# A second buffer for the G blocks, a halved W3 load and finer waits in the projection stages of a post-norm attention layer

**Trace summary.** How to read it: one execution, slowest core, us unless ns; L and a number is a source line. 1 busy time by engine, 2 the same in 40 slices (tenths; PEclk the granted TensorE clock), 3 DMA queues, 4 the chain that set the end, 5 groups by cost and what they waited for, 6 DMA issues and landing times.

```text
span 2637.0 us, 34207 instructions; the slowest of 8 cores (2628.1 to 2637.0 us)
## 1 busy us (share of the span) xinstructions
PE 2563.0 (97%) x12692; PEld 1178.4 (45%) x12692; DVE 1287.7 (49%) x2695; ACT 548.8 (21%) x657; POOL 67.4 (3%) x118
## 2 busy tenths in 40 slices
PE   6989999999999999999989999999999999999996
PEld 2444444444444444444434444444444444444442
DVE  1311335555555555555542122555555555555555
ACT  0022122222222222222212111222222222222221
POOL 3000000000000000000010000000000000000000
PEclk9989999999999999999989999999999999999998
DMA  9941132333333333332276102223323233333321
GB/s 162 150 136 64 64 73 64 72 77 72 73 72 75 82 82 82 73 72 73 71 159 127 48 33 69 68 73 74 75 72 72 72 78 82 84 78 73 72 68 56
DMA packets 321202, 212.49 MB, mean 81 GB/s; under 512 B 269200, under 2 KB 285584, under 8 KB 320528
## 3 DMA queue, kind: packets, MB, share of 16 engines
q1 hardware_dynamic: 285936, 147.39, 23.7%
q0 software_dynamic: 26656, 46.14, 9.6%
q10 hardware_dynamic: 8448, 16.78, 1.7%
HBM read 113.82 MB, written 54.53 MB: 64 GB/s over the span
## 4 chain that ended last, share of the span: by engine, by line
PE 95%; DMA 2%; DVE 2%; ACT 1%; issue 1%; POOL 0%; DVEq 0%; ACTq 0%; SPq 0%; POOLq 0%
PE psO L315 34%; PE psS L306 33%; PE psS L272 8%; PE psS L285 8%; PE psO L337 8%; PE ps L257 2%; PE psT L325 1%; DMA VP<-w 1%; DMA gts<-GT 1%; PE ps L292 0%; ACT Pb L701 0%; DVE x L499 0%; ACT GT L672 0%; DVE scor L445 0%; POOL VP L151 0%
## 5 line engine op out<-in xcount | busy, mean ns | idle before, releaser
L315 PE MATMUL psO<-VP,PT 128*128 128x512 bf16 x4096 | 899.1, 380 | 8.8 <-DVE x L499 8.8
L306 PE MATMUL psS<-XT,qtt 128*128 128x512 bf16 x4096 | 903.9, 379 | 2.4 <-DVE csb L439 1.2
L315 PEld LDWEIGHTS psO<-VP,PT 128*128 128x128 bf16 x4096 | 401.8, 98 | 495.9 <-issue 15.8
L306 PEld LDWEIGHTS psS<-XT,qtt 128*128 128x128 bf16 x4096 | 398.1, 98 | 472.1 <-issue 3.4
L445 DVE TENSOR_SCALAR_CACHE_REDUCE scor<-psS,csb 128x1024 f32<-128x1024 f32 x256 | 327.8, 1282 | 301.6 <-PE psS L306 290.2
L701 ACT ACTIVATE Pb<-scor,stats 128x4096 bf16<-128x4096 f32 x64 | 237.4, 3709 | 518.3 <-DVE stats L458 518.3
L532 DVE SCALAR_TENSOR_TENSOR attn<-psO,stats,r2b 128x512 f32<-128x512 f32 x128 | 96.2, 751 | 434.4 <-PE psO L315 434.4
L285 PE MATMUL psS<-XT,Mb 128*128 128x512 bf16 x1024 | 232.4, 388 | 13.0 <-ACT GT L672 12.5
L337 PE MATMUL psO<-wqT,aqT 128*128 128x512 fp8e4 x1024 | 233.0, 381 | 6.2 <-ACT aqT L709 6.2
L272 PE MATMUL psS<-W,XT 128*128 128x512 bf16 x1024 | 226.3, 382 | 3.2 <-DVE VP L427 3.1
L427 DVE TENSOR_TENSOR VP<-psS,b4b 128x512 bf16<-128x512 f32 x128 | 88.4, 692 | 247.5 <-PE psS L272 247.4
(11 more groups left out here) (76 smaller groups left out, 845.9 us busy)
## 6 DMA issues: line engine op xcount, KB each, us to landing
r2b<-xt SPq DMA_DIRECT2D x64, 512.0 KB, 4.3
out<-x SPq DMA_DIRECT2D x64, 512.0 KB, 4.3
XT<-xf POOLq DMA_DIRECT2D x16, 1024.0 KB, 47.6
gts<-GT ACTq DMA_DIRECT2D x16, 1024.0 KB, 4.3
qtt<-gts POOLq DMA_DIRECT2D x64, 256.0 KB, 3.0
x<-wt SPq DMA_DIRECT2D x16, 512.0 KB, 4.3
VP<-w3t POOLq DMA_DIRECT2D x8, 256.0 KB, 15.4
VP<-w POOLq DMA_DIRECT2D x8, 256.0 KB, 16.9
```

What stands on the lines that cost most here:

```text
L306: mm = e.matmul(psS[:, j % 4, :], qtt[:, i % 2, c, :], XT[:, c, j * TBW:(j + 1) * TBW], start=(c == 0), stop=(c == 7))
L315: mm = e.matmul(psO[:, h, :], PT[:, t, :], VP[:, t, h * TBW:(h + 1) * TBW], start=(t == 0), stop=(t == LAST), skip_group_check=True)
```

**Old kernel.**

| | before |
|---|---|
| median of 3 runs | 2637.75 us (2632.6 to 2704.13) |
| profiled execution: own time / span of its slowest core | 2638.58 / 2637.0 us |
| spans of the 8 cores | 2628.1 to 2637.0 us |
| TensorE busy | 2563.0 us, 97% |
| VectorE / ScalarE busy | 49% / 21% |
| chain that ended last: TensorE / DMA / VectorE / ScalarE | 95% / 2% / 2% / 1% |
| 16 DMA engines, first 118 us | busy nearly all the time |

**Reference program.**

```python
def attn(x, W1, b1, W2, b2, W3, b3, W4, b4):          # x: (16, 4096, 1024) f32
    Q, K, V = x @ W1 + b1, x @ W2 + b2, x @ W3 + b3
    p = softmax(einsum('bse,bte->bst', Q, K) / sqrt(1024))
    return einsum('bst,bte->bse', p, V) @ W4 + b4

def ffn(x, weight):                                    # ternary weights, 8-bit activations
    w_scale = mean(abs(weight)) + 1e-8
    w_q = clip(round(weight / w_scale), -1, 1)
    a_scale = max(abs(x), axis=-1) + 1e-8
    z = round(clip(x / a_scale * 127, -128, 127))
    return (z @ w_q.T) * (w_scale * a_scale / 127)

x = layernorm(x + attn(x, ...))
x = layernorm(x + ffn(x, weight))
```

**Patch.**

- W3 is loaded as two column halves: first the left half of each of its eight row blocks together with the block of W4, then the eight right halves, with semaphores of their own. The loads of x and of W1 and W2 come behind them as before.
- In `fuse`, and in the bias products behind it, TensorE waits for the copy of each bank instead of for all copies of a pass; the first pass of M takes its first row of banks in the order 1, 2, 3, 0.
- The G blocks alternate between two buffers, GT0 and GT1, with a store semaphore each. GT1 shares space with tiles of the attention loop, so VectorE waits once a batch, before its first score copy, for the stores out of GT1. The tile `attn` moves to the pool of the loop.
- ScalarE starts the G copies once `gb` is there; the wait for the last bias scalar moves on TensorE behind the first G block.

```diff
+            for k in range(8):
+                e.dma_start(out=W3T[:, k, 0:TBW], in_=w3t[k * 128:(k + 1) * 128, 0:TBW]
+                            ).then_inc(ld_wp[k], 16)
+                e.dma_start(out=W4S[:, k, :], in_=w4[k * 128:(k + 1) * 128, :]
+                            ).then_inc(ld_wp[k], 16)
+            for k in range(8):
+                e.dma_start(out=W3T[:, k, TBW:D], in_=w3t[k * 128:(k + 1) * 128, TBW:D]
+                            ).then_inc(ld_w3b[k], 16)
-            pair(W3T, W4S, w3t, w4)
...
             def fuse(l, r, first):
                 for p in range(2):
-                    if first == 0 and p == 1:
-                        e.wait_ge(v_w, 4)
-                        e.wait_ge(a_w, 4)
-                    elif first and p == 0:
-                        e.wait_ge(v_b, 2)
-                        e.wait_ge(v_v, kv(0, 3, 7))
-                    elif p == 1:
-                        e.wait_ge(v_w, 12)
-                        e.wait_ge(a_w, 12)
                     for k in range(8):
                         if p == 0:
                             e.wait_ge(ld_wp[k], 64 if first else 32)
-                        for eb in range(4):
+                        elif first == 0:
+                            e.wait_ge(ld_w3b[k], 16)
+                        for eb in ((1, 2, 3, 0) if first and p == 0 and k == 0 else range(4)):
+                            if k == 0 and p == 1:
+                                e.wait_ge(v_w, 8 * first + eb + 1)
+                                e.wait_ge(a_w, 8 * first + eb + 1)
+                            elif k == 0 and first and eb == 1:
+                                e.wait_ge(v_b, 2)
+                            elif k == 0 and first and eb == 0:
+                                e.wait_ge(v_v, kv(0, 3, 7))
...
+                if b == 0 and k == 0:          # in gproj, before its column products
+                    e.wait_ge(v_b, 4)
...
             e.wait_ge(v_const, 1)              # bias product with W4
-            e.wait_ge(v_w, 8)
-            e.wait_ge(a_w, 8)
+            e.wait_ge(v_w, 6)
+            e.wait_ge(a_w, 6)
...
+            e.wait_ge(v_w, 8)                  # behind it, before vproj
+            e.wait_ge(a_w, 8)
...
-            e.wait_ge(v_w, 16)                 # bias products with W2, W1
-            e.wait_ge(a_w, 16)
             for w, bias, bank in ((W2T, 0, 4), (W1T, 8, 6)):
+                e.wait_ge(v_w, 15 if bank == 4 else 16)
...
+            e.wait_ge(a_w, 16)
...
-            e.wait_ge(v_b, 4)                  # ahead of the first gproj
...
+                e.wait_ge(st_g[1], 64 * (b + 1))   # VectorE, before the loop of a batch
...
             def gevac(b, k):
-                if b or k:
-                    e.wait_ge(st_g, 16 * (b * NTB + k))
+                GT = (GT0, GT1)[k % 2]
+                if b or k >= 2:
+                    e.wait_ge(st_g[k % 2], 16 * (b * 4 + k // 2))
...
-                            in_=GT[:].rearrange("p t c s -> p t (c s)")).then_inc(st_g, 16)
+                            in_=GT[:].rearrange("p t c s -> p t (c s)")).then_inc(st_g[k % 2], 16)
...
-            e.wait_ge(v_b, 4)                  # ScalarE, before the G copies
+            e.wait_ge(v_b, 3)
```

More of the change, by code:

```diff
@@ L62, in build_nc @@
         ld_wp = [sem("ld_wp%d" % i) for i in range(8)]
+        ld_w3b = [sem("ld_w3b%d" % i) for i in range(8)]
         ld_x = [sem("ld_x%d" % i) for i in range(NTB)]
@@ L65, in build_nc @@
         st_m, ld_w34, ld_m = sem("st_m"), sem("ld_w34"), sem("ld_m")
-        st_g = sem("st_g")
+        st_g = [sem("st_g0"), sem("st_g1")]
         ld_q = [sem("ld_q0"), sem("ld_q1")]
@@ L92, in build_nc @@
         b4b = sb("b4b", [128, D])
-        GT = sb("GT", [128, 4, 8, 128], BF16)
+        GT0 = sb("GT0", [128, 4, 8, 128], BF16)
         ident = sb("ident", [128, 128], BF16)
@@ L104, in build_nc @@
         qtt = sb("qtt", [128, 2, 8, 128], BF16)
-        attn = sb("attn", [128, D])
         x1 = [sb("x1_%d" % i, [128, D]) for i in range(2)]
@@ L115, in build_nc @@
             onesq = sb("onesq", [128, 128], F32, p0)
+            GT1 = sb("GT1", [128, 4, 8, 128], BF16, p0)
             ps8 = p0.enter_context(nc.psum_tensor("ps8", [128, 8, TBW], F32))
@@ L123, in build_nc @@
             aqT = sb("aqT", [128, 8, 128], BF16, p2)
+            attn = sb("attn", [128, D], F32, p2)
             psS = p2.enter_context(nc.psum_tensor("psS", [128, 4, TBW], F32))
@@ L186, in gpsimd_program @@
                     if i % 4 == 0:
-                        e.wait_ge(st_g, 16 * (b * NTB + i // 4 + 1))
+                        e.wait_ge(st_g[i // 4 % 2], 16 * (b * 4 + i // 8 + 1))
                     if i >= 2:
```

**Effect.** New time over old: 0.9909, so faster.

The changed kernel takes 2609.35 us (median of 6), the kernel before 2635.86 (median of 6, three of them measured beside the changed kernel); the ratio is 0.9909, 95% interval 0.9897 to 0.9921: 24 us, 0.9%, faster.

The account below looks back on a forecast made before the run. TensorE, 97% of the span, was taken to bound the kernel, so savings in its early pauses reach the end almost whole: 6.1 + 2.1 + 4.5 + 11.3 + 5.5 = 29.5 us. Forecast 2608 us, within 2597 to 2625, a gain of 1.1%.

Parts of the forecast that it names:

- The stalls of TensorE for the G copies, 11.3 us, go: G blocks: TensorE's three waits for copies into the one buffer, 11.3 us, vanish, as a second buffer gives stores time to land.
- Two slow stretches behind the stalls give back 5.5 us: G blocks: 48 matmuls after a stall took 13.38 us, elsewhere 10.54; two such stretches give back about 5.5 us.
- The first G block keeps its price: First G block, 16.62 us for 64 matmuls: no store before it, so no gain there.
- Three quarters of the bytes in three quarters of 24.3 us, 6.1 us less, "if the rate holds": First pass of W3 x W4: only half of W3 ahead of its last block, so 6.1 us less at an unchanged rate.
- Six pauses at the borders of stages, 2.1 + 4.5 us: Waits per bank: pass change of 2.29 us nearly all saved; five other waits for all copies, say 4.5 us in sum.
- The 15.66 us: Second pass of W3 x W4, taken as 15.66 us long; W3's second halves should arrive ahead of it.
- The new wait before the first score copy hides: Attention loop: the wait before the first score copy, once a batch, should hide behind four score blocks.
- Slower at a lower granted clock, 2660 us: Attention loop: clock 2% lower with fewer pauses, 51 us less the 29.5, about 2660 us; slower by over 2%: chance 0.04.

**Why the prediction was right, and where its terms were off.**

The forecast was a gain of 29.5 us, to 2608 us; measured were 2609.35 us and a gain of 24 to 26.5. The main cause of the gain is the second G buffer: with one buffer put back alone the kernel took 13.9 us more, and the kernel before with the second buffer alone 12.7 us less. The finer waits carry 7.9 us and the halved load of W3 5.0, each by undoing it alone.

- *The stalls of TensorE for the G copies, 11.3 us, go.* Right. The list of waits gave them rightly, for the slowest core; on the eight cores of before they are 9.3 to 11.3, 10.4 on average. The chain of waits, whose pieces between the G products come to 24.1 us, would have doubled them, as TensorE still had products for free banks in those pieces. With one buffer put back the stalls came to 9.8 to 13.3 us on the eight cores.
- *Two slow stretches behind the stalls give back 5.5 us.* The mechanism was right, the size was not: it was read from the slowest core of one execution. Behind the first stall (5.1 to 6.4 us in before) the 48 products were slow on all eight cores, 12.9 to 13.5 us against 10.5; behind the third on two of the eight only (stalls of 2.2 and 3.1 us; stalls of 2.5 and 2.6 us on other cores were followed by 10.5, so at this length the length alone does not decide). So a typical core had 2.3 to 3.0 us to give back, not 5.5. That this is the clock, and that it falls because TensorE stands still, was shown by filling the stalls with products that nobody needs: granted clock 1.00 and 10.52 us behind the first stall, with the DMA engines about as busy as without filling (0.37 of the time against 0.43). In before the windows tell it as follows, on the slowest core, the same kind of products ahead of the third stall and behind it, at a mean granted clock of 1.00 and of 0.78, so partly at the lower of its two levels, 1.2 GHz in place of 2.4:

```profile
197.00:207.50 10.50, 10.50 (x55) 4.84 (x55) 0.00 (x0) 3.86 (x6) 0.00 (x0) 1.00 0.00 0
...
215.00:228.00 13.00, 13.00 (x48) 5.24 (x47) 0.00 (x0) 3.70 (x6) 0.00 (x0) 0.78 0.00 0
```

  The Trainium skill (TensorE: Matmul & The Clock Gate, section What's actually happening) puts it as "the default state is throttled, and activity releases the throttle"; the filled stalls agree (10.52 us in place of 12.1 to 13.3).
- *The first G block keeps its price.* Nearly right: 15.7 to 16.7 us in before, 15.5 to 16.9 after. It comes behind 128 products of a single column and has no store before it; its mean granted clock was 0.84 on the slowest core of before. No run tested why.
- *Three quarters of the bytes in three quarters of 24.3 us, 6.1 us less, "if the rate holds".* This step failed in size: the rate did not hold. Over 10 to 30 us the cores looked at moved 147 to 154 GB/s with halves and 167 to 170 with whole rows, the DMA engines full in both; the last awaited block came 3.5 us earlier than with W3 whole, and the time shows 5.0. The smaller packets (1288 against 1724 bytes on average on one core) are the likely reason, argued and not isolated. The Trainium skill (DMA: Bandwidth & Descriptors, section Why small descriptors are slow (HBM only)) names a fixed cost of about three cycles per packet beside one per 32 bytes; as an estimate from that figure these sizes differ by 2%, so the direction agrees with the 12% of that core's trace and the size does not.
- *Six pauses at the borders of stages, 2.1 + 4.5 us.* Right for the pauses: with the coarse waits put back, about 6.5 us came back on every core, 1.5 of them at the pass change. The time, 7.9 us, holds something more that the forecast left out, the clock behind the pass change: after that pause of 2.29 us the second pass took 15.6 to 15.7 us on four of the eight cores of before, at a mean granted clock of 0.89 on cores 1 and 4, and 13.97 on the other four, at 1.00 on cores 0, 5 and 6. The 15.66 us that the prediction took as the length of this pass was itself such a slow stretch. With the finer waits, at a pause of 0.83 us, it was 14.1 to 14.2 us on all eight.
- *The new wait before the first score copy hides.* Right: VectorE's copy came 0.5 us later behind the products than before, and TensorE ran 80 products on end.
- *Slower at a lower granted clock, 2660 us.* It did not come: the clocks of the cores rose from 0.990-0.993 to 0.993-0.995, and from the fifth value block on the kernel took 2408.5 us where it took 2407.8.

That the total came so close is partly luck. The gain was put 4.8 us too high (29.5 against 24.7 between undisturbed executions), and it was taken from a time 4.5 us too high: 2637.75 us was the median of three executions, one of them disturbed, and the undisturbed ones of before have a median of 2633.3. The two errors cancel. With the terms as the traces gave them (load 3.5, pauses 6.5, stalls 10.4, clock behind them 2.3 to 3.0, clock behind the pass change 1.7 on half of the cores) the sum is 22.7 to 25.1 us.

**What to carry to other kernels.**

When a buffer on its way to DRAM stalls the engine that fills it, price the second buffer from the list of waits of that engine, not from the chain, and add what the clock loses behind each stall that is followed by a lower granted clock; here that was 10 us and 2 to 3. Read such clock terms on all cores, since the slowest core of one execution carries its own bad luck, and compare each stretch that looks normal with the same products elsewhere: the pass of 15.66 us was a slow one, 13.97 on other cores. When a load is cut so that a part comes first, the parts may come more slowly per byte: here three quarters of the bytes took some 85 to 90% of the time.

**What the hardware showed that was not expected.**

A stall of 5.1 to 8.7 us for the G copies cost TensorE 1.6 to 3.0 us more behind it, on every core, in before and with one buffer put back; one of 2.2 to 3.1 us cost 1.7 to 2.9 on some cores and nothing on others, in the same execution. The pause of 2.3 to 2.4 us at the pass change did the same: 15.6 to 15.7 us for the 64 products behind it on half of the cores, 13.97 on the other half. The start has another bound close by: the weights W1 and W2 land at about 99 us before and after alike (the next load of SyncE's queue, which waits for them, is issued at 98.71 us on core 4 of before and at 99.19 on core 6 after), while TensorE now wants them at 106.24 us, not 115.50. A line of the queue's timeline and one of the chain, both after, show it:

```profile
99.19 46.43 SPq L222 DMA_DIRECT2D x<-wt  x5
```

```profile
106.24 15.14 PE ps L268 x70
```

As an estimate from these two, 7 us more could be cut ahead of that product on this core before these weights are late (4.5 us on core 0, from 100.26 and 104.75); no kernel here tried it.
